# One decoder layer on eight cores: the own tokens' root by Ln and Exp, identity turnings spread over the wait, expert weights loaded before Q's

## The chip, the cores and the metric

The kernel runs on one Trainium2 chip, on all 8 NeuronCores at once. Each core runs the same program on its own part of the tokens, and the cores do not talk to each other. The metric is the device time in microseconds of the slowest core, taken as the median of several executions. A core has five engines that matter here, each with its own instruction queue: TensorE (PE in the rows), VectorE (DVE), ScalarE (ACT), GpSimd (POOL) and SyncE (SP, which only issues DMAs). An instruction waits at the head of its engine's queue until its semaphores are there, and everything behind it in that queue waits too.

## The reference, cut to what matters

The input x has 4 batches of 1024 tokens with 256 features. It is normalised once, and the result feeds both an attention with 16 heads of 128 and a feed-forward block; both are added to x.

```
def _layernorm(x, axis=-1, eps=1e-05):
    m = jnp.mean(x, axis=axis, keepdims=True)
    v = jnp.var(x, axis=axis, keepdims=True)
    return (x - m) / jnp.sqrt(v + eps)
...
xn = _layernorm(x, axis=-1)
x = x + attn(xn, Wq, Wk, Wv, Wo) + ffn(xn, gate_w, up_w, down_w, expert_weight, gamma, beta)
```

The attention is causal: `softmax(q k^T / sqrt(128)) v`, then `Wo`. The feed-forward is `square(relu(xn @ up_w)) @ down_w`, plus `xn @ expert_weight` times the sum of each token's two largest `xn @ gate_w`, and then a second layer norm with gamma and beta. What the change touches is the root `1 / sqrt(v + eps)` of the first layer norm, the loads of the first weights, and what TensorE does until the first normalised tokens arrive.

## The kernel before, in words

Each core owns 512 query tokens (four tiles of 128, called own) of one batch and needs the other 512 tokens of that batch (others) for keys and values. Every float32 product is made from three matmuls of two halves: `hi`, a copy rounded to fp32r, made by ScalarE, and `lo`, what the rounding left, made by VectorE or GpSimd (`low`, L468). So each weight tile and each activation tile must be split before TensorE can use it.

The order of the work is a list of steps written out by hand (PROLOGUE, then PERIOD for each head, then EPILOGUE). Each engine goes through the same list and issues what belongs to it; so a step's place in the list sets its place in each engine's queue. This change is all in the prologue, the first 20 us:

- SP issues the loads (L401 to L411): the own tokens in two parts, Q's and K's first weights `raw[0]` (L402), the expert and gate weights `eg_raw` (L403), the others' tokens, the up weights, V's weights and the mask.
- VectorE takes statistics of the own tokens (step `norm`, L819 and L825) and then, in `deviations_by_dve` (L381 to L394), the root of four numbers per partition: a first guess from the bits, and two Halley-like steps and a Newton-like step, 13 small instructions, most of them waiting for the one before (`link`). Then it scales own tiles 0, 2 and 3 (L841). Tile 1 is scaled by ScalarE (L734), which needs the `offset` made last.
- TensorE runs 44 turnings of an identity matrix (WARM_UP, L543) as soon as the identity is there, and then turns the four own tiles (step `xturn`, L557), each as soon as it is scaled. `warm` steps (L549) are single turnings of the identity at places in the list.
- ScalarE copies the turned tiles to `hi` (L698), VectorE makes their `lo` (L855).
- TensorE then multiplies: `expert` of own tile 0 (18 wide matmuls for tiles 1 to 3 come later), `qk` of head 0 (Q as step `qk 0 2`, the own keys as `qk 0 0`), and the rest. VectorE meanwhile takes the statistics of the others, their root, reads out `expert` (L871, L872), makes `qk_lo` (L861, L863) and scales the others' tiles 5 and 6 (L841 again, tile `w_raw_or_others`). TensorE turns these, and VectorE's `lo` of them (L855, `xT_lo`) releases `qk 0 1`, the keys of the others. Its first matmul, `ps<-xT_lo,w_hi`, is used below as a mark of where a core stands.
- GpSimd makes `lo` of Q's and K's weights (`split 0`, which then issues the next load into the same place, L465), of the expert's (`split 4`), and of the first part of the up weights (`split 5`), in the order of the list.

Of the kernel before, what the change touches and what calls it, by code (L numbers as in the profile page):

```python
# [1 line left out]

# [1 line left out]

# [6 lines left out]
ALU = mybir.AluOpType  # L11
ACT = mybir.ActivationFunctionType
# [25 lines left out]
TAIL = NT - 2  # L38
GROUP = 32
GROUPS = P // GROUP  # L40
WARM_UP = 44
POOL_LO = tuple(range(TAIL))
SLOTS = QT * (QT + 1) // 2

# [17 lines left out]


PROLOGUE = [
    ("split", 0, 0, "pool"), ("norm", 0, 0, None), ("scale", 0, 0, "dve"), ("split", 4, 0, "pool"), ("scale", 0, 2, "dve"),
    ("scale", 0, 1, "act"), ("scale", 0, 3, "dve"), ("xturn", 0, 0, 4), ("xturn", 0, 1, 1), ("xturn", 0, 2, 3), ("xturn", 0, 3, 5),
    ("split", 5, 0, "pool"), ("norm", 0, 1, None), ("warm", 0, 0, 2), ("expert", 0, 0, 1), ("split", 2, 0, "pool"), ("qk", 0, 2, 5),
    ("qk", 0, 0, 3), ("warm", 0, 1, 0), ("warm", 0, 2, 1), ("scale", 0, 7, "act"), ("scale", 0, 4, "act"), ("split", 5, 1, "pool"),
# [82 lines left out]
def layer_kernel(nc, x, x_own, w, up_w, down_w, eg_w, causal, gamma, beta, out):  # L151
    with ExitStack() as ctx:  # L152
# [46 lines left out]
        stats = sb("stats", [P, NT, 6])  # L199
        moments = sb("moments", [P, NT, 2])  # L200
        rstd, shifted, halved, tmp, tmp2 = (sb(n, [P, NT]) for n in ("rstd", "shifted_variance", "negated_half_of_it", "tmp", "tmp2"))
        guess, offset = sb("guess", [P, NT]), sb("negated_mean_by_rstd", [P, NT])
        top8, top2 = sb("top8", [P, QT, 8]), sb("top2", [P, QT])
        neg_max, prob_sum, prob_rcp = (sb(n, [P, 4 * QT]) for n in ("neg_max", "prob_sum", "prob_rcp"))
# [14 lines left out]
        s_wlo = [sem(f"weights_split{i}") for i in range(4)]  # L219
        s_pool, s_dve = sem("pool_chain"), sem("vector_chain")  # L220
        s_const = sem("constants_made")
        s_moments, s_rstd, s_offset = sem("moments_made"), sem("rstd_made"), sem("offset_made")
        s_eghi, s_eglo, s_uphi, s_uplo, s_dnhi, s_dnlo = (sem(n) for n in ("eg_hi", "eg_split", "up_hi", "up_split", "down_hi", "down_split"))
        s_uplo_pool = sem("up_split_by_pool")
# [130 lines left out]
        def deviations(engine, link, ts):  # L355
# [17 lines left out]
            link(engine.tensor_tensor(t, t, r, ALU.mult))  # L373
            return times_sum(r, t, 1.5 ** 2, r)

        def deviations_by_dve(dve, link, half):

            ts = slice(half * QT, half * QT + QT)
            h, t, s, u, again, made, var = (bank(SMALL_BANK, (7 * half + n) * NT, QT) for n in range(7))
            g, s2, r = guess[:, ts], tmp[:, ts], tmp2[:, ts]  # L380
            dve.tensor_scalar(h, moments[:, ts, 1], EPS, -0.5, ALU.add, ALU.mult)  # L381
            link(dve.tensor_scalar(var, moments[:, ts, 1], EPS, None, ALU.add))
            link(dve.tensor_scalar(g.bitcast(I32), var.bitcast(I32), -0.5, RSQRT_GUESS, ALU.mult, ALU.add))
            link(dve.tensor_tensor(t, h, g, ALU.mult))
            dve.tensor_tensor(s, t, g, ALU.mult)
            link(dve.tensor_tensor(s2, t, g, ALU.mult))
            link(dve.scalar_tensor_tensor(out=u, in0=s, scalar=5.0 / 3.0, in1=s2, op0=ALU.add, op1=ALU.mult))
            link(dve.scalar_tensor_tensor(out=r, in0=u, scalar=1.25, in1=g, op0=ALU.add, op1=ALU.mult))
            link(dve.scalar_tensor_tensor(out=again, in0=h, scalar=1.5 ** 3, in1=r, op0=ALU.mult, op1=ALU.mult))
            link(dve.tensor_tensor(u, again, r, ALU.mult))  # L390
            dve.scalar_tensor_tensor(out=made, in0=u, scalar=1.5 ** 2, in1=r, op0=ALU.add, op1=ALU.mult)
            dve.scalar_tensor_tensor(out=rstd[:, ts], in0=u, scalar=1.5 ** 2, in1=r, op0=ALU.add, op1=ALU.mult).then_inc(s_rstd, 1)
            dve.wait_ge(s_rstd, half + 1)
            dve.scalar_tensor_tensor(out=offset[:, ts], in0=made, scalar=-1.0, in1=moments[:, ts, 0], op0=ALU.mult, op1=ALU.mult).then_inc(s_offset, 1)  # L394
# [4 lines left out]
        def _(sp):  # L399
            for a in range(2):  # L400
                sp.dma_start(acc[:, 2 * a:2 * a + 2, :], x_own[:, 2 * a:2 * a + 2, :]).then_inc(s_own[a], 16)  # L401
            sp.dma_start(raw[0], w[0, 0]).then_inc(s_first[0], 16)  # L402
            sp.dma_start(eg_raw, eg_w).then_inc(s_eg, 16)  # L403
            for a in range(2):
                rest = x[BLOCK:P].rearrange("p (t a) d -> p a t d", a=2)[:, a]
                sp.dma_start(others[a * BLOCK:(a + 1) * BLOCK], rest).then_inc(s_others, 16)
# [40 lines left out]
        def _(pool):  # L447
# [30 lines left out]
            for kind, n, i, where in STEPS:  # L478
                if kind == "split":
# [6 lines left out]
                    elif where != "pool":  # L486
                        continue
                    elif n == EG:
                        pool.wait_ge(s_eghi, 1)
                        low(eg_flat[1], eg_raw, eg_flat[0]).then_inc(s_eglo, 1)  # L490
                    elif n == UP:
# [31 lines left out]
        def _(pe):  # L523
# [17 lines left out]

            for _ in range(WARM_UP):
                pe.transpose(bank(0, 0, P), ident[:, :], ident[:, :])  # L543
            for kind, n, i, where in STEPS:
                if kind == "warm":
                    if i == 0:
                        pe.wait_ge(s_moments, 1)
                    for _ in range(where):
                        pe.transpose(bank(0, 0, P), ident[:, :], ident[:, :])  # L549
                elif kind == "xturn":  # L550
# [143 lines left out]

        @block.scalar
        def _(act):
            def hi(dst, src, scale=1.0):
                return act.activation(dst, src, ACT.Copy, scale=scale)  # L698

            for kind, n, i, where in STEPS:  # L700
# [27 lines left out]
                elif kind == "xturn":  # L728
                    act.wait_ge(s_xt, i + 1)
                    hi(x_out(i, (xq_hi, xT_hi)), turned(i, where)).then_inc(s_xthi, 1)  # L730
                elif kind == "scale" and where == "act":

                    act.wait_ge(s_offset, i // QT + 1)
# [73 lines left out]
        @block.vector  # L807
        def _(dve):
            links = [0]

            def link(ins):

# [15 lines left out]
            for kind, n, i, where in STEPS:  # L828
                if kind == "norm":
# [6 lines left out]
                        statistics(x_tile(t), t)  # L836
                    take_moments(i * QT, i * QT + QT)
                    dve.wait_ge(s_moments, i + 1)
                    deviations_by_dve(dve, link, i)
                elif kind == "scale" and where == "dve":  # L840
                    dve.tensor_scalar(xn_tile(i), x_tile(i), moments[:, i, 0:1], rstd[:, i:i + 1], ALU.subtract, ALU.mult).then_inc(s_xn, 1)  # L841
                elif kind == "split" and where == "dve":
# [171 lines left out]
```

## Time and profile before

| | us |
|---|---|
| median of 3 runs | 298.62 |
| lowest and highest of them | 298.18, 298.69 |
| the profiled execution | 298.76 |
| its span (slowest core, number 7) | 297.0 |
| span of the other seven cores | 293.7 to 296.0 |
| TensorE busy on core 7 | 287.7 (97%) |
| VectorE, ScalarE, GpSimd busy on core 7 | 223.2, 186.4, 166.8 |

The span runs from a core's first to its last instruction; the profiled execution took 1.76 us more than the longest span. Each core has a trace of its own from the same execution, and rows of several cores are used below. Busy time says little by itself: on core 7 TensorE was busy in all of the 230 us between 60 and 290 but 0.31 us. "Granted clock" is the share of TensorE's full clock that the chip granted in a stretch: 1.00 is 2.4 GHz, 0.50 is 1.2 GHz.

### The profile page before, as it was taken

The numbers are of one execution on the slowest core, as the hardware profiler recorded it, in microseconds if no ns is written. First come the engines' busy times: TensorE is split into PE (matmuls) and PEld (weight loads), VectorE is DVE, ScalarE is ACT, GpSimd is POOL, SyncE is SP. The second block draws the span as 40 slices with busy tenths as digits, with TensorE's granted clock in tenths as the row PEclk, the third lists the DMA queues.
The fourth block names the chain that finished last, engine by engine and source line by source line (L and its number), as shares of the span: only waits on it lengthen the run. The fifth ranks groups of instructions, "written<-read, shape, count | busy, mean of one in ns | idle before, by whom it ended". The sixth has DMA issues, their size and how long they took to land.

```text
span 297.0 us, 5476 instructions; the slowest of 8 cores (293.7 to 297.0 us)
## 1 busy us (share of the span) xinstructions
PE 287.7 (97%) x1816; PEld 261.4 (88%) x1816; DVE 223.2 (75%) x491; ACT 186.4 (63%) x387; POOL 166.8 (56%) x182
## 2 busy tenths in 40 slices
PE   7599999999999999999999999999999999999995
PEld 7489999898989899898989898989898989898994
DVE  2986559658789779777977787868786868586784
ACT  1536755556666767575757585858475857676752
POOL 1542599338387868366845766395638571747010
PEclk9779999999999999999999999999999999999999
DMA  5976602442654455435443635164525251515101
GB/s 150 290 180 176 76 0 72 110 105 58 178 151 113 112 137 139 111 99 150 125 126 81 167 102 148 46 175 110 158 56 155 61 155 35 130 40 154 47 2 72
DMA packets 28732, 33.80 MB, mean 114 GB/s; under 512 B 8736, under 2 KB 25248, under 8 KB 28576
## 3 DMA queue, kind: packets, MB, share of 16 engines
q1 hardware_dynamic: 26464, 26.11, 33.8%
q0 software_dynamic: 2240, 7.34, 10.2%
q8 instruction: 15, 0.25, 0.4%
q14 instruction: 13, 0.11, 0.1%
HBM read 12.20 MB, written 0.52 MB: 43 GB/s over the span
## 4 chain that ended last, share of the span: by engine, by line
PE 93%; DVE 2%; DMA 2%; issue 1%; POOL 0%; ACT 0%; DVEq 0%; SPq 0%
PE ps L534 89%; PE ps L676 2%; DMA acc_y<-x_own 2%; DVE acc_y L841 1%; PE ps L642 1%; PE ps L557 1%; POOL up_or_pT L468 0%; ACT up_or_pT L698 0%; DVE acc_y L951 0%; DVE stats L819 0%; PE ps L549 0%; DVEq L152 0%; DVE up_or_pT L936 0%; DVE moments L825 0%; SPq L401 0%
## 5 line engine op out<-in xcount | busy, mean ns | idle before, releaser
L468 POOL TENSOR_TENSOR w_lo<-w_raw_or_others,w_hi 128x512 fp32r<-128x512 f32 x32 | 41.4, 1295 | 37.4 <-ACT w_hi L698 37.3
L468 POOL TENSOR_TENSOR up_or_pT<-xq_eg_or_moved,up_or_pT 128x512 fp32r<-128x512 f32 (+2 forms) x42 | 41.9, 1020 | 35.1 <-ACT up_or_pT L698 35.0
L774 ACT ACTIVATE prob_or_up_raw<-ps,neg_max 128x256 f32<-128x256 f32 (+1 forms) x64 | 50.6, 791 | 11.0 <-DVE neg_max L908 10.9
L908 DVE CUSTOM_DVE_ANT_0 ps<-ps,mask 128x256 f32<-128x256 f32 (+1 forms) x64 | 52.2, 835 | 5.5 <-PE ps L534 4.6
L468 POOL TENSOR_TENSOR up_or_pT<-down_or_moved,up_or_pT 128x512 fp32r<-128x512 f32 (+2 forms) x42 | 42.1, 1016 | 17.9 <-ACT up_or_pT L698 17.8
L698 ACT ACTIVATE qk_hi<-ps 128x512 fp32r<-128x512 f32 x48 | 28.5, 597 | 33.8 <-PE ps L534 32.5
L863 DVE TENSOR_TENSOR qk_lo<-ps,qk_hi 128x512 fp32r<-128x512 f32 x32 | 22.0, 689 | 25.3 <-ACT qk_hi L698 25.3
L534 PE MATMUL ps<-w_lo,xT_hi 128*128 128x256 f32 x128 | 37.4, 292 | 0.0
L534 PE MATMUL ps<-xT_lo,w_hi 128*128 128x512 f32 x92 | 36.3, 395 | 0.1
L534 PE MATMUL ps<-xT_hi,w_hi 128*128 128x512 f32 x92 | 36.4, 395 | 0.0
L534 PE MATMUL ps<-w_hi,xT_lo 128*128 128x256 f32 x128 | 36.3, 284 | 0.0
L534 PE MATMUL ps<-xT_hi,w_lo 128*128 128x512 f32 x92 | 36.2, 394 | 0.0
L534 PE MATMUL ps<-w_hi,xT_hi 128*128 128x256 f32 x128 | 36.0, 282 | 0.0
L921 DVE STREAM_TRANSPOSE blocks_or_down_raw<-prob_or_up_raw 128x512 f32<-128x512 f32 (+1 forms) x48 | 27.8, 606 | 8.8 <-ACT prob_or_up_raw L774 7.2
L534 PE MATMUL ps<-qk_hi,qk_lo 128*128 128x512 f32 (+1 forms) x96 | 34.3, 357 | 0.0
L534 PE MATMUL ps<-qk_hi 128*128 128x512 f32 (+1 forms) x96 | 34.2, 357 | 0.0
L534 PE MATMUL ps<-qk_lo,qk_hi 128*128 128x512 f32 (+1 forms) x96 | 34.2, 356 | 0.0
L534 PE MATMUL ps<-up_or_pT,v_or_hidden 128*128 128x256 f32 (+7 forms) x156 | 29.8, 317 | 0.1
L534 PE MATMUL ps<-up_or_pT,v 128*128 128x512 f32 (+5 forms) x144 | 29.6, 326 | 0.2 <-POOL up_or_pT L468 0.2
L698 ACT ACTIVATE up_or_pT<-xq_eg_or_moved 128x512 fp32r<-128x512 f32 (+2 forms) x48 | 23.3, 520 | 10.2 <-PE ps L534 9.8
L698 ACT ACTIVATE up_or_pT<-down_or_moved 128x512 fp32r<-128x512 f32 (+2 forms) x42 | 20.4, 520 | 11.6 <-PE ps L534 9.9
L951 DVE SCALAR_TENSOR_TENSOR acc_y<-ps,prob_rcp,acc_y 128x256 f32<-128x256 f32 x63 | 27.0, 469 | 0.9 <-PE ps L534 0.8
(124 smaller groups left out, 649.8 us busy)
## 6 DMA issues: line engine op xcount, KB each, us to landing
xq_eg_or_moved<-blocks_or_down_raw SPq DMA_DIRECT2D x128, 80.0 KB, 2.3
down_or_moved<-blocks_or_relu SPq DMA_DIRECT2D x112, 80.0 KB, 2.1
w_raw_or_others<-w POOLq DMA_DIRECT2D x28, 256.0 KB, 3.6
w_raw_or_others<-w SPq DMA_DIRECT2D x4, 256.0 KB, 8.2
prob_or_up_raw<-up_w SPq DMA_DIRECT2D x2, 512.0 KB, 8.7
blocks_or_down_raw<-down_w SPq DMA_DIRECT2D x1, 1024.0 KB, 7.4
acc_y<-x_own SPq DMA_DIRECT2D x2, 256.0 KB, 3.9
w_raw_or_others<-x SPq DMA_DIRECT2D x2, 256.0 KB, 7.6
```

Of the source, the lines that this page charges most:

```text
L468: return pool.tensor_tensor(dst, raw, high.bitcast(F32), ALU.subtract)
L534: mm = pe.matmul(dst, w_parts[a], m_parts[c], start=first and i == 0, stop=final and i == 2)
L557: mm = pe.transpose(bank(where, (k * len(tiles) + a) * P, P), xn_tile(t)[:, k * P:(k + 1) * P], ident[:, :])
L642: mm = pe.transpose(bank(where, t * P, P), prob_at(t)[:, i * P:(i + 1) * P], ident[:, :])
L676: mm = pe.matmul(bank(pieces[-1][0], OWN - queries, queries), v[:, h], seen, start=False, stop=a == 1)
L698: return act.activation(dst, src, ACT.Copy, scale=scale)
L774: act.activation(prob_at(i), sc_cols(i), ACT.Exp, bias=neg_max[:, at:at + 1], scale=-1.0, accum_out=prob_sum[:, at:at + 1]).then_inc(s_exp, 1)
L841: dve.tensor_scalar(xn_tile(i), x_tile(i), moments[:, i, 0:1], rstd[:, i:i + 1], ALU.subtract, ALU.mult).then_inc(s_xn, 1)
L863: ins = dve.tensor_tensor(qk_out(n, i, qk_lo), qk_in(n, i, where), h, ALU.subtract)
L908: dve.tensor_tensor_reduce(out=sc_cols(i), in0=sc_cols(i), in1=mask[:, S - 2 * P * (i + 1):S], scale=1.0, scalar=MASKED, op0=ALU.add, op1= ...
L921: ins = dve.transpose(blocks_of(n, gs, i), keys)
L951: ins = dve.scalar_tensor_tensor(out=acc[:, t, :], in0=bank(where, a * D, D), scalar=prob_rcp[:, at:at + 1], in1=acc[:, t, :], op0=ALU.mul ...
```

## The change

The own tokens' root is now made by two engines. ScalarE computes `Ln` of the variance (scaled by 2 to the -44, with eps as a bias from memory) and then `Exp` of minus half of it; VectorE improves that by one Newton step. One table set with both functions is named at ScalarE's start. The others' root stays as it was. The expert weights are loaded before Q's and K's, split first by ScalarE and by GpSimd, and GpSimd's part now waits until VectorE has scaled all three of its own tiles. TensorE's 44 turnings become 26, and 15 more follow in five runs, each behind a wait on VectorE's chain.

```diff
-WARM_UP = 44
+LN_SCALE = 2.0 ** -44
+WARM_UP = 26
+HOLD = ((2, 4), (4, 4), (5, 4), (6, 2), (7, 1))
...
 PROLOGUE = [
-    ("split", 0, 0, "pool"), ("norm", 0, 0, None), ("scale", 0, 0, "dve"), ("split", 4, 0, "pool"), ("scale", 0, 2, "dve"),
+    ("norm", 0, 0, None), ("split", 4, 0, "pool"), ("scale", 0, 0, "dve"), ("split", 0, 0, "pool"), ("scale", 0, 2, "dve"),
...
+        def own_log():
+            return tmp[:, 0:QT], guess[:, 0:QT]
+
+        def own_deviations(dve, link):
+            ts = slice(0, QT)
+            h, t, s, made = (bank(SMALL_BANK, n * NT, QT) for n in range(4))
+            g = own_log()[1]
+            link(dve.tensor_scalar(h, moments[:, ts, 1], EPS, -0.5, ALU.add, ALU.mult))
+            dve.wait_ge(s_root, 2)
+            link(dve.tensor_tensor(t, h, g, ALU.mult))
+            link(dve.tensor_tensor(s, t, g, ALU.mult))
+            dve.scalar_tensor_tensor(out=made, in0=s, scalar=1.5, in1=g, op0=ALU.add, op1=ALU.mult)
+            dve.scalar_tensor_tensor(out=rstd[:, ts], in0=s, scalar=1.5, in1=g, op0=ALU.add, op1=ALU.mult).then_inc(s_rstd, 1)
+            dve.wait_ge(s_rstd, 1)
+            dve.scalar_tensor_tensor(out=offset[:, ts], in0=made, scalar=-1.0, in1=moments[:, ts, 0], op0=ALU.mult, op1=ALU.mult).then_inc(s_offset, 1)
...
         def _(sp):
+            sp.dma_start(eg_raw, eg_w).then_inc(s_eg, 16)
             sp.dma_start(raw[0], w[0, 0]).then_inc(s_first[0], 16)
-            sp.dma_start(eg_raw, eg_w).then_inc(s_eg, 16)
...
                     elif n == EG:
+                        pool.wait_ge(s_xn, sum(step[0] == "scale" and step[2] < QT and step[3] == "dve" for step in STEPS))
                         pool.wait_ge(s_eghi, 1)
...
             for _ in range(WARM_UP):
                 pe.transpose(bank(0, 0, P), ident[:, :], ident[:, :])
+            for links, turnings in HOLD:
+
+                pe.wait_ge(s_dve, links)
+                for _ in range(turnings):
+                    pe.transpose(bank(0, 0, P), ident[:, :], ident[:, :])
             for kind, n, i, where in STEPS:
                 if kind == "warm":
-                    if i == 0:
-                        pe.wait_ge(s_moments, 1)
...
         def _(act):
+            act.preload_act_table_set("natural_log_exp_and_others")
...
+                elif (kind, i) == ("norm", 0):
+                    log, root = own_log()
+                    act.wait_ge(s_bias, 2)
+                    act.wait_ge(s_moments, 1)
+                    act.activation(log, moments[:, 0:QT, 1], ACT.Ln, bias=root_bias[:, 0:1], scale=LN_SCALE).then_inc(s_root, 1)
+                    act.wait_ge(s_root, 1)
+                    act.activation(root, log, ACT.Exp, bias=root_bias[:, 1:2], scale=-0.5).then_inc(s_root, 1)
...
         def _(dve):
             links = [0]
+            dve.memset(root_bias[:, 0:1], EPS * LN_SCALE).then_inc(s_bias, 1)
+            dve.memset(root_bias[:, 1:2], 0.5 * math.log(LN_SCALE)).then_inc(s_bias, 1)
...
-                    deviations_by_dve(dve, link, i)
+                    if i == 0:
+                        own_deviations(dve, link)
+                    else:
+                        deviations_by_dve(dve, link, i)
```

Three queues change their order. The first is ScalarE's, from the start to the first turned tile (`eg_loaded` and `first_weights_loaded0` are the arrivals of the expert's and of Q's and K's weights). Before:

```order
L698 ACT_TABLE_LOAD
L698 ACTIVATE w_hi<-w_raw_or_others 128x512 [waits first_weights_loaded0]
L698 ACTIVATE xq_eg_or_moved<-v_tail_or_eg_raw 128x528 [waits eg_loaded]
L734 ACTIVATE acc_y<-acc_y,negated_mean_by_rstd,rstd 128x256 [waits offset_made]
L698 ACTIVATE xq_eg_or_moved<-ps 128x2x128 [waits x_turned] x4
```

And now:

```order
L722 ACT_TABLE_LOAD
L762 ACTIVATE tmp<-moments,biases_of_log_and_exp 128x4 [waits moments_made,root_biases_made]
L764 ACTIVATE guess<-tmp,biases_of_log_and_exp 128x4 [waits first_root_by_act]
L725 ACTIVATE xq_eg_or_moved<-v_tail_or_eg_raw 128x528 [waits eg_loaded]
L725 ACTIVATE w_hi<-w_raw_or_others 128x512 [waits first_weights_loaded0]
L768 ACTIVATE acc_y<-acc_y,negated_mean_by_rstd,rstd 128x256 [waits offset_made]
L725 ACTIVATE xq_eg_or_moved<-ps 128x2x128 [waits x_turned] x4
```

The two small activations stand first, the two weight copies have changed places, and the scaling of own tile 1 still stands behind both. The second is GpSimd's, from the mask to the first split of the up weights. Before:

```order
L473 MEMSET mask 128x768
L468 TENSOR_TENSOR w_lo<-w_raw_or_others,w_hi 128x512 [waits weights_hi0,pool_chain]
L465 DMA w_raw_or_others<-w 128x512 [waits weights_split0]
L468 TENSOR_TENSOR xq_eg_or_moved<-v_tail_or_eg_raw,xq_eg_or_moved 128x528 [waits eg_hi]
L468 TENSOR_TENSOR up_or_pT<-prob_or_up_raw,up_or_pT 128x2x256 [waits up_hi]
```

And now:

```order
L494 MEMSET mask 128x768
L489 TENSOR_TENSOR xq_eg_or_moved<-v_tail_or_eg_raw,xq_eg_or_moved 128x528 [waits eg_hi,xn_made,pool_chain]
L489 TENSOR_TENSOR w_lo<-w_raw_or_others,w_hi 128x512 [waits weights_hi0]
L486 DMA w_raw_or_others<-w 128x512 [waits weights_split0]
L489 TENSOR_TENSOR up_or_pT<-prob_or_up_raw,up_or_pT 128x2x256 [waits up_hi]
```

The expert's split and that of Q's and K's weights, with the load behind it, have changed places, and the first of them waits for `xn_made` as well. The third is TensorE's, from the identity to the first turned tile. Before:

```order
L543 MATMUL ps<-ident 128x128 [waits constants_made]
L543 MATMUL ps<-ident 128x128 x43
L557 MATMUL ps<-ident,acc_y 128x128 [waits xn_made]
L557 MATMUL ps<-ident,acc_y 128x128
L557 MATMUL ps<-ident,acc_y 128x128 [waits xn_made_by_act]
```

And now:

```order
L565 MATMUL ps<-ident 128x128 [waits constants_made]
L565 MATMUL ps<-ident 128x128 x25
L570 MATMUL ps<-ident 128x128 [waits vector_chain]
L570 MATMUL ps<-ident 128x128 x3
L570 MATMUL ps<-ident 128x128 [waits vector_chain]
L570 MATMUL ps<-ident 128x128 x3
L570 MATMUL ps<-ident 128x128 [waits vector_chain]
L570 MATMUL ps<-ident 128x128 x3
L570 MATMUL ps<-ident 128x128 [waits vector_chain]
L570 MATMUL ps<-ident 128x128
L570 MATMUL ps<-ident 128x128 [waits vector_chain]
L582 MATMUL ps<-ident,acc_y 128x128 [waits xn_made]
```

Of 44 turnings 26 stay at the front, and 4, 4, 4, 2 and 1 come one after another behind VectorE's second, fourth, fifth, sixth and seventh linked instruction (two statistics, four statistics, and the first three of the Newton step).

## Rows read from the trace of the kernel before

**Rows 1.** All cores: span and mean granted TensorE clock

```profile
core 4: 296.0 us, clock 0.997
core 5: 293.7 us, clock 1.000
...
core 7: 297.0 us, clock 0.989
```

**Rows 2.** Core 7 by stretches: engines' busy us, then granted clock, DMA share, GB/s

```profile
10.00:15.00 5.00, 3.23 (x17) 3.00 (x18) 4.79 (x10) 2.69 (x7) 2.75 (x4) 0.65 0.93 303
15.00:20.00 5.00, 5.00 (x20) 4.00 (x19) 3.76 (x22) 1.16 (x3) 2.42 (x3) 0.67 0.80 168
```

**Rows 3.** Core 7, timeline: start, us, engine, line, instruction, [idle before <-releaser]

```profile
1.52 6.54 PE L543 MATMUL ps<-ident 128*128 128x128 f32 x44 [1.52 <-POOL ident L471]
...
7.07 0.38 DVE L825 BATCH_NORM_AGGREGATE moments<-stats 128x2 f32<-128x6 f32 x4
...
8.81 1.27 POOL L468 TENSOR_TENSOR w_lo<-w_raw_or_others,w_hi 128x512 fp32r<-128x512 f32 x1 [6.66 <-ACT w_hi L698]
9.20 0.64 ACT L698 ACTIVATE xq_eg_or_moved<-v_tail_or_eg_raw 128x528 fp32r<-128x528 f32 x1 [0.54 <-DMA v_tail_or_eg_raw<-eg_w]
...
9.48 0.16 DVE L394 SCALAR_TENSOR_TENSOR negated_mean_by_rstd<-ps,moments 128x4 f32<-128x4 f32 x1
9.56 3.02 DVE L841 TENSOR_SCALAR acc_y<-acc_y,moments,rstd 128x256 f32<-128x256 f32 x3
9.75 0.59 ACT L734 ACTIVATE acc_y<-acc_y,negated_mean_by_rstd,rstd 128x256 f32<-128x256 f32 x1
...
11.12 1.32 POOL L468 TENSOR_TENSOR xq_eg_or_moved<-v_tail_or_eg_raw,xq_eg_or_moved 128x528 fp32r<-128x528 f32 x1
...
13.79 0.43 DVE L855 TENSOR_TENSOR xq_eg_or_moved<-ps,xq_eg_or_moved 128x256 fp32r<-128x256 f32 x1 [0.20 <-ACT xq_eg_or_moved L698]
...
19.27 2.43 PE L534 MATMUL ps<-xq_eg_or_moved 128*128 128x264 f32 x18
...
24.24 0.48 PE L534 MATMUL ps<-xT_lo,w_hi 128*128 128x512 f32 x1
```

**Rows 4.** Core 4, timeline of the same stretch

```profile
9.57 1.05 DVE L841 TENSOR_SCALAR acc_y<-acc_y,moments,rstd 128x256 f32<-128x256 f32 x3
...
9.71 0.65 ACT L698 ACTIVATE xq_eg_or_moved<-v_tail_or_eg_raw 128x528 fp32r<-128x528 f32 x1 [1.73 <-DMA v_tail_or_eg_raw<-eg_w]
10.26 0.59 ACT L734 ACTIVATE acc_y<-acc_y,negated_mean_by_rstd,rstd 128x256 f32<-128x256 f32 x1
...
10.75 0.36 ACT L698 ACTIVATE xq_eg_or_moved<-ps 128x256 fp32r<-128x256 f32 x1
...
11.79 1.09 DVE L855 TENSOR_TENSOR xq_eg_or_moved<-ps,xq_eg_or_moved 128x256 fp32r<-128x256 f32 x3 [0.22 <-ACT xq_eg_or_moved L698]
...
13.10 0.40 PE L534 MATMUL ps<-xq_eg_or_moved,w_hi 128*128 128x512 f32 x1
...
16.10 0.60 ACT L698 ACTIVATE qk_hi<-ps 128x512 fp32r<-128x512 f32 x1 [0.59 <-PE ps L534]
...
18.32 1.68 DVE L841 TENSOR_SCALAR w_raw_or_others<-w_raw_or_others,moments,rstd 128x256 f32<-128x256 f32 x2
18.55 1.30 POOL L468 TENSOR_TENSOR up_or_pT<-prob_or_up_raw,up_or_pT 128x512 fp32r<-128x512 f32 x1 [1.21 <-ACT up_or_pT L698]
...
22.56 0.47 PE L534 MATMUL ps<-xT_lo,w_hi 128*128 128x512 f32 x1
```

**Rows 5.** Core 5, timeline of the same stretch

```profile
11.36 1.08 DVE L855 TENSOR_TENSOR xq_eg_or_moved<-ps,xq_eg_or_moved 128x256 fp32r<-128x256 f32 x3 [0.22 <-ACT xq_eg_or_moved L698]
...
17.89 0.72 DVE L841 TENSOR_SCALAR w_raw_or_others<-w_raw_or_others,moments,rstd 128x256 f32<-128x256 f32 x2
18.59 1.27 POOL L468 TENSOR_TENSOR up_or_pT<-prob_or_up_raw,up_or_pT 128x512 fp32r<-128x512 f32 x1 [1.82 <-ACT up_or_pT L698]
...
21.20 0.47 PE L534 MATMUL ps<-xT_lo,w_hi 128*128 128x512 f32 x1
```

More of the change, by code:

```diff
@@ L1 @@
 from contextlib import ExitStack
+import math
 import numpy as np
@@ L201, in layer_kernel @@
         rstd, shifted, halved, tmp, tmp2 = (sb(n, [P, NT]) for n in ("rstd", "shifted_variance", "negated_half_of_it", "tmp", "tmp2"))
+        root_bias = sb("biases_of_log_and_exp", [P, 2])
         guess, offset = sb("guess", [P, NT]), sb("negated_mean_by_rstd", [P, NT])
@@ L221, in layer_kernel @@
         s_const = sem("constants_made")
+        s_bias, s_root = sem("root_biases_made"), sem("first_root_by_act")
         s_moments, s_rstd, s_offset = sem("moments_made"), sem("rstd_made"), sem("offset_made")
```

## The prediction, made before the change was timed

> **What bounds the kernel now.** I read the table of cores first, because the metric is the slowest of eight [rows 1]. Core 7 ends last, at 297.0 us; core 4 follows at 296.0; core 5 is the quickest at 293.7. Core 7 alone has a granted clock well under 1. So I asked where the three part, and took the timelines of the first 25 us. The mark is the first matmul on the others' keys: it starts at 24.24 on core 7, 22.56 on core 4 and 21.20 on core 5 [rows 3 to 5]. From the mark to the end it is 297.0 - 24.24 = 272.8, 296.0 - 22.56 = 273.4 and 293.7 - 21.20 = 272.5 us. Behind the mark all cores take the same time within a microsecond: TensorE is the bound there, nothing of the change lies there, and what a core wins before the mark it keeps. The whole question is when the slowest core reaches the mark.
>
> Two stretches lead to it. The first ends with the last `lo` of the own tiles on VectorE: 13.79 + 0.43 = 14.22 on core 7, 11.79 + 1.09 = 12.88 on core 4, 11.36 + 1.08 = 12.44 on core 5. The second goes from there to the mark: 10.02, 9.68 and 8.76 us.
>
> What sets the first stretch differs by core. On core 7 it is VectorE's three scalings: 3.02 us, where core 4 needs 1.05 for the same three [rows 3, 4]. GpSimd was at `w_lo` from 8.81 to 10.08 and at the expert's `lo` from 11.12 to 12.44 meanwhile; on core 4 no such run falls into the scalings. On core 4 it is ScalarE: after 1.73 us of idling for the expert weights it copies them at 9.71, and only then scales own tile 1, from 10.26 to 10.85, while VectorE was done at 10.62 [rows 4]. TensorE turns tile 1 before tiles 2 and 3, so all wait for that.
>
> **The change part by part, on core 7.** *Root.* Before, from the moments' end (7.07 + 0.38 = 7.45) to the first scaling at 9.56 it is 2.11 us for 13 instructions with 11 waits, 0.19 a link. New: a copy of 512 columns takes 0.60 and of 256 columns 0.36 [rows 4], so 0.12 is fixed; scale and bias from memory make 0.59 out of 0.36, 0.115 each. `Ln` and `Exp` on four columns with one bias from memory come to 0.24 each. Three hand-overs at 0.11 (9.64 to 9.75, VectorE to ScalarE [rows 3]), then four links at 0.19: 7.45 + 0.33 + 0.48 + 0.76 = 9.02, **0.54 earlier**. Ends: both activations for nothing, 1.0 earlier; both at the whole 0.59, 0.2 later. The nearest row is that of ScalarE's own 256 columns, less the columns, hence 0.24. The table load at the start stays one, beside the first transfers; VectorE's two fills lie in its idle time before 3.4. The `w_hi` copy that stood ahead on ScalarE now stands behind these two, and it could not start before 8.0 to 9.7 anyway.
>
> *GpSimd.* The expert's `lo` waits for all three scalings, and Q's `lo` stands behind it. So nothing of GpSimd can run beside them, and they take core 4's 1.05: **1.97 less**, ending at 9.02 + 1.05 = 10.07 in place of 12.58. I see no reason for either end to be far from that. Behind it: expert's `lo` 1.32, to 11.4; Q's `lo` 1.27, to 12.7; then the next load's issue. On core 4 Q's first matmul came at 13.10 [rows 4], so 0.4 us of cover is left; without it Q's product slips by what is missing, and VectorE, which reads it only after the others' root, would not notice a few tenths.
>
> *Loads.* The expert's and Q's weights change places on SP's queue. The one that arrives second now is Q's. On ScalarE its copy (0.64 by the expert's, as wide within 3%) again stands ahead of the scaling of tile 1. So what the expert's arrival set before, Q's arrival sets now: on core 7 the scaling stays at 9.75 to 10.34. Ends: arrival 0.3 later, or so early that VectorE's 10.07 decides, 0.3 earlier on core 7 and 0.8 on core 4. Neither row shows the order changing the second arrival, so I take nothing.
>
> *The first stretch on core 7.* The later of 10.07 and 10.34 decides: of 2.5 us won on VectorE 0.3 is lost to ScalarE. From the start of ScalarE's scaling to the last `lo` core 4 took 12.88 - 10.26 = 2.62 us; so 9.75 + 2.62 = 12.37, **1.85 earlier** than 14.22.
>
> *The second stretch.* It is VectorE's: the others' statistics and root (unchanged), Q's and K's `lo`, then two scalings. On core 4 these took 1.68 us because GpSimd's `lo` of the up weights began at 18.55, between them; on core 5 it began at 18.59, with the second about done, and they took 0.72 [rows 4, 5]. The Trainium skill's page "SBUF — State Buffer", section "SBUF: two separate sides", says that VectorE in its two-port forms and GpSimd take a shared port pair as an exclusive lock for a whole instruction. By that rule, with which the trace agrees (1.68 against 0.72), the collision moves rather than goes: core 7's mark would come at 22.05, and by core 5's row at 21.1, the slowest core being the same by both. By rows alone: ScalarE goes to the up weights only after Q's and K's `hi`, so with these earlier the split comes earlier against VectorE. I take core 4's 9.68 for every core, not core 5's 8.76; that keeps 0.9 us as the low end.
>
> *Turnings.* 26 of them take 26 x 6.54 / 44 = 3.9 us at core 7's mean, and the other 15 follow before 8.8, when VectorE's chain passes; the first scaled tile comes at about 9.4. They cost nothing as work. What they do for the clock: on core 7 it stood at 0.65 and 0.67 of full (1.2 GHz for part of it) from 10 to 20 us [rows 2], after TensorE had done next to nothing since 1.52 + 6.54 = 8.06. There the second stretch took 10.02, 0.34 more than core 4's. I take the clock as held, and 9.68.
>
> **Sum.** Core 7: 12.37 + 9.68 = 22.05 for 24.24, so a span of 297.0 - 2.2 = 294.8. But then core 4 is the slowest: its first stretch waits for the second weights in both kernels, its second pays the collision in both. Its 296.0 stays. The slowest core goes from 297.0 to 296.0: **1.0 us less**, not 2.2. The profiled execution took 298.76, 1.76 over its span; 296.0 + 1.76 = 297.8. It lies 0.14 above the median of 298.62, so I say **297.7**. A measurement of this kernel tells about 0.2% from no change, 0.6 us: faster is under 298.0, slower over 299.2.
>
> **The rivals.**
> *Second weights set it everywhere.* Core 7's collisions may be this execution's; in others the slowest core may be one like core 4 whose second weights came half a microsecond later. That core wins nothing: 298.4. For it: core 4 is only 1.0 behind and rests on an arrival. Against: the three runs shown lie within 0.5 us of one another and of the profiled one, as if something like core 7 were nearly always there. Chance 0.27.
>
> *The clock is lost.* Between the last short run at about 8.8 and tile 1 at 10.9 core 4's TensorE would have one tile to turn; before, it ran identities longer. Place: the own turnings, expert tile 0 and the twelve products of Q and K. Price: as on core 7, +0.34, or 298.1, still faster or the same; if the low level lasts through the 18 matmuls of expert tiles 1 to 3 too, which took 2.43 at full clock [rows 3], they take as much again, and TensorE had no wait left there on core 7: 296.0 + 0.34 + 2.43 + 1.76 = 300.5. It decides for slower from +1.45 on, some 2.2 us longer at the low level than core 7 had. I put this case at 299.6 and 0.13. The Trainium skill's page "TensorE: Matmul & The Clock Gate", section "What's actually happening", has the low level as the default that only activity lifts, which speaks against cutting the opening run from 44 to 26; no row here shows 26.
>
> *No collision on core 4.* If the up weights' split comes late enough there, 0.9 less: cores at 295.2 decide, 297.0. Chance 0.08, for the order of arrival on core 5 was a matter of 0.02 us.
>
> **How the numbers follow.** The forecast has 0.52, with 297.2 to 298.2 as its own range: arrivals by 0.3 either way and the next cores. Faster: 0.52 + 0.08 less the 0.04 of the forecast that falls above 298.0, so 0.56. Same: 0.27 + 0.04 = 0.31. Slower: 0.13. The range goes from 296.9 to 299.1, which takes in the first rival and the mild end of the clock's.
>
> **What would show it.** Right: three own scalings at about 1.05 us on every core; ScalarE's scaling of tile 1 just behind the copy of Q's weights, idling before it for their DMA; the mark of the slowest core near 22.6; 272.4 to 273.4 us behind it. Wrong: a granted clock of 0.5 in the products of Q and K; the own scalings released by something else; the mark on core 4-like cores before 21.8, which would mean that the second weights no longer decide; a tail over 273.5.

## The result, and the profile after the change

The changed kernel takes 297.06 us (median of 6 runs, 296.81 to 297.44); the kernel before, on the same chip, 298.34 (297.84 to 298.69). The ratio is 0.9956, 95% interval [0.9943, 0.997]: **faster by 0.4%**, 1.28 us, where the prediction had 0.9. On a second chip the same two kernels gave 297.41 and 298.85, ratio 0.9953 [0.9935, 0.9972]. Medians and ratios, here and below, leave out the executions of over 310 us, in which some cores had a mean granted clock of 0.83 to 0.93.

The profiled execution took 296.88, 1.78 over its longest span. The table of cores:

```profile
core 2: 295.1 us, clock 0.997
...
core 4: 292.0 us, clock 1.000
...
core 7: 293.7 us, clock 0.994
```

Core 7 is the second quickest now, and core 2 ends last. Core 2's timeline, beside [rows 3, 4]:

```profile
5.68 0.38 DVE L861 BATCH_NORM_AGGREGATE moments<-stats 128x2 f32<-128x6 f32 x4
6.16 0.30 ACT L762 ACTIVATE tmp<-moments,biases_of_log_and_exp 128x4 f32<-128x4 f32 x1 [4.16 <-DVE moments L861]
6.49 0.30 ACT L764 ACTIVATE guess<-tmp,biases_of_log_and_exp 128x4 f32<-128x4 f32 x1
...
7.57 0.16 DVE L395 SCALAR_TENSOR_TENSOR negated_mean_by_rstd<-ps,moments 128x4 f32<-128x4 f32 x1
7.65 1.05 DVE L880 TENSOR_SCALAR acc_y<-acc_y,moments,rstd 128x256 f32<-128x256 f32 x3
...
8.85 1.31 POOL L489 TENSOR_TENSOR xq_eg_or_moved<-v_tail_or_eg_raw,xq_eg_or_moved 128x528 fp32r<-128x528 f32 x1 [6.70 <-DVE acc_y L880]
9.41 0.63 ACT L725 ACTIVATE w_hi<-w_raw_or_others 128x512 fp32r<-128x512 f32 x1 [1.87 <-DMA w_raw_or_others<-w]
9.95 0.58 ACT L768 ACTIVATE acc_y<-acc_y,negated_mean_by_rstd,rstd 128x256 f32<-128x256 f32 x1
...
10.59 0.88 PE L582 MATMUL ps<-ident,acc_y 128*128 128x128 f32 x6 [1.60 <-ACT acc_y L768]
...
11.48 1.09 DVE L894 TENSOR_TENSOR xq_eg_or_moved<-ps,xq_eg_or_moved 128x256 fp32r<-128x256 f32 x3 [0.22 <-ACT xq_eg_or_moved L725]
...
18.01 1.68 DVE L880 TENSOR_SCALAR w_raw_or_others<-w_raw_or_others,moments,rstd 128x256 f32<-128x256 f32 x2
18.23 1.31 POOL L489 TENSOR_TENSOR up_or_pT<-prob_or_up_raw,up_or_pT 128x512 fp32r<-128x512 f32 x1 [1.56 <-ACT up_or_pT L725]
...
22.25 0.47 PE L556 MATMUL ps<-xT_lo,w_hi 128*128 128x512 f32 x1
```

Read it downwards. The three own scalings take 1.05 (on all eight cores), and GpSimd's expert split starts only when they are over. They end at 8.70, but ScalarE has idled 1.87 us for Q's weights, copies them at 9.41 and scales tile 1 at 9.95; TensorE, which turned tile 0 at 8.61, stands idle 1.60 us for it. The last own `lo` ends at 11.48 + 1.09 = 12.57, 2.62 after ScalarE's start on tile 1, as on core 4 before; this 2.62 is there on all eight cores, within 0.01. In the second stretch GpSimd's up split begins inside VectorE's two scalings of the others, which take 1.68: 22.25 - 12.57 = 9.68, the row of core 4 again. The tail is 295.1 - 22.25 = 272.85.

Core 4 is the other case:

```profile
9.74 1.09 DVE L894 TENSOR_TENSOR xq_eg_or_moved<-ps,xq_eg_or_moved 128x256 fp32r<-128x256 f32 x3 [0.22 <-ACT xq_eg_or_moved L725]
...
16.27 0.73 DVE L880 TENSOR_SCALAR w_raw_or_others<-w_raw_or_others,moments,rstd 128x256 f32<-128x256 f32 x2
...
17.18 1.29 POOL L489 TENSOR_TENSOR up_or_pT<-prob_or_up_raw,up_or_pT 128x512 fp32r<-128x512 f32 x1
...
19.56 0.47 PE L556 MATMUL ps<-xT_lo,w_hi 128*128 128x512 f32 x1
```

Its Q weights came early (first stretch over at 10.83), the up split begins behind the scalings, these take 0.73 and the second stretch 8.73. Core 7 shows a third. Its stretches (busy us of PE, PEld, DVE, ACT, POOL, then granted clock, DMA share, GB/s) and its timeline:

```profile
10.00:15.00 5.00, 4.72 (x20) 3.92 (x19) 4.46 (x22) 2.31 (x6) 3.58 (x4) 0.66 0.89 277
15.00:20.00 5.00, 5.00 (x40) 4.74 (x39) 4.32 (x16) 3.58 (x7) 2.70 (x3) 1.00 0.55 122
```

```profile
10.43 1.09 DVE L894 TENSOR_TENSOR xq_eg_or_moved<-ps,xq_eg_or_moved 128x256 fp32r<-128x256 f32 x3 [0.22 <-ACT xq_eg_or_moved L725]
...
17.51 0.73 DVE L880 TENSOR_SCALAR w_raw_or_others<-w_raw_or_others,moments,rstd 128x256 f32<-128x256 f32 x2
18.45 1.27 POOL L489 TENSOR_TENSOR up_or_pT<-prob_or_up_raw,up_or_pT 128x512 fp32r<-128x512 f32 x1 [1.72 <-ACT up_or_pT L725]
...
21.07 0.47 PE L556 MATMUL ps<-xT_lo,w_hi 128*128 128x512 f32 x1
```

The clock was at 0.50 from 11.2 to 14.6, over most of Q's and K's products. Their `hi` on ScalarE came later, so the up split behind them came later too and missed the scalings: 21.07 - 11.52 = 9.55. The low level cost a little less than the collision that it prevented. Core 1 did the same (9.57). Core 7 before had missed the collision in the same way, at 0.50 from 11.5 to 18.3:

```profile
20.68 0.73 DVE L841 TENSOR_SCALAR w_raw_or_others<-w_raw_or_others,moments,rstd 128x256 f32<-128x256 f32 x2
21.63 1.27 POOL L468 TENSOR_TENSOR up_or_pT<-prob_or_up_raw,up_or_pT 128x512 fp32r<-128x512 f32 x1 [3.90 <-ACT up_or_pT L698]
```

### The profile page after: what moved, and what is told of

It reads as the page before. It is cut to its first block, busy times and chain, and to the rows that moved or that the text cites. A ratio compares the mean times of both kernels' runs of the same rounds, so it can differ in the third digit from the quotient of the medians.

```text
span 295.1 us, 5469 instructions; the slowest of 8 cores (292.0 to 295.1 us)
## 1 busy us (share of the span) xinstructions
PE 286.5 (97%) x1813; PEld 260.0 (88%) x1813; DVE 221.2 (75%) x486; ACT 187.6 (64%) x389; POOL 166.8 (57%) x182
## 3 DMA queue, kind: packets, MB, share of 16 engines
q0 software_dynamic: 2240, 7.34, 11.2%
## 4 chain that ended last, share of the span: by engine, by line
PE 91%; DVE 3%; DMA 2%; ACT 1%; issue 1%; POOL 0%; SPq 0%; DVEq 0%
PE ps L556 87%; DMA w_raw_or_others<-w 2%; PE ps L701 2%; PE ps L667 1%; DVE w_raw_or_others L880 1%; DVE stats L855 0%; POOL up_or_pT L489 0%; DVE xq_eg_or_moved L894 0%; PE ps L582 0%; ACT up_or_pT L725 0%; DVE acc_y L990 0%; SPq L422 0%; ACT w_hi L725 0%; DVE qk_lo L902 0%; DVE qk_lo L900 0%
```

## The experiments

The claim: the own scalings are freed by GpSimd's wait; then the arrival of Q's weights sets the slowest core's first stretch, and the collision with the up split its second. The rivals: the new root makes the gain; the turnings make it; the wait or the new order alone makes it. In the table "own scalings" are VectorE's three, "others' scalings" its two behind them, and the second stretch goes from the last own `lo` to the mark. "Low" counts the cores that show a granted clock of 0.50 between 10 and 20 us; the four columns before the last are read from all eight cores of one execution each.

| kernel | ratio to before, 95% | own scalings | others' scalings | second stretch | low | slowest span |
|---|---|---|---|---|---|---|
| changed | 0.9956 [0.9943, 0.997] | 1.05 | 0.73 to 1.68 | 8.73 to 9.68 | 2 | 295.1 |
| changed, second chip | 0.9953 [0.9935, 0.9972] | 1.05 | 0.73 to 1.68 | 8.73 to 9.68 | 2 | 295.2 |
| e1 | 0.9982 [0.9963, 1.0001] | 1.05 to 3.11 | 0.72 to 1.79 | 8.73 to 9.80 | 5 | 296.7 |
| e2 | 1.0018 [1.0002, 1.0033] | 1.05 | 0.73 | 8.73 to 11.80 | 6 | 297.0 |
| b1 | 1.004 [1.0025, 1.0055] | 1.05 | 0.73 | 9.22 to 13.51 | 6 | 297.7 |
| e3 | 0.9953 [0.9937, 0.997] | 1.05 | 0.73 to 1.74 | 8.97 to 9.74 | 4 | 295.3 |
| e4 | 0.9965 [0.9946, 0.9984] | 1.05 | 0.73 to 1.68 | 8.73 to 9.69 | 3 | 295.3 |
| e6 | 0.9959 [0.9942, 0.9976] | 1.05 | 0.72 to 0.73 | 8.71 to 9.56 | 3 | 296.1 |
| e9 | 0.9959 [0.9946, 0.9972] | 1.05 | 1.68 | 9.67 to 9.69 | 0 | 295.3 |
| e8 | 0.9936 [0.9917, 0.9956] | 1.05 | 0.73 | 8.72 to 8.73 | 0 | 294.5 |
| e5 | 0.9931 [0.9908, 0.9954] | 1.05 | 0.72 to 1.68 | 9.21 to 11.09 | 0 | 295.1 |
| e5 again | 0.9931 [0.9911, 0.995] | 1.05 | 0.73 | 9.22 to 11.44 | 2 | 296.0 |
| e7 | 0.9944 [0.9918, 0.9969] | 1.05 | 0.72 to 0.73 | 9.20 to 9.58 | 0 | 294.4 |

**e1, without GpSimd's wait.**

```diff
                     elif n == EG:
-                        pool.wait_ge(s_xn, ...)
                         pool.wait_ge(s_eghi, 1)
```

> The changed kernel without GpSimd's wait for the own scalings. Theory A (the win is that GpSimd no longer runs beside VectorE's own scalings): the three scalings take 2.0 us or more again on most cores and 3 on a late one, but much of that hides behind ScalarE's scaling of tile 1; the slowest core loses 0.3 to 1.0 us against the change, a ratio to the kernel before of 0.997 to 0.999. Theory B (the win is an earlier arrival of the weights after the loads changed places), theory C (the shorter root) and theory D (TensorE's clock): the ratio stays at 0.9956 within 0.001.

The slowest core's timeline:

```profile
9.36 3.11 DVE L879 TENSOR_SCALAR acc_y<-acc_y,moments,rstd 128x256 f32<-128x256 f32 x3
9.40 1.32 POOL L489 TENSOR_TENSOR xq_eg_or_moved<-v_tail_or_eg_raw,xq_eg_or_moved 128x528 fp32r<-128x528 f32 x1 [7.25 <-ACT xq_eg_or_moved L724]
...
10.68 1.32 POOL L489 TENSOR_TENSOR w_lo<-w_raw_or_others,w_hi 128x512 fp32r<-128x512 f32 x1
...
23.99 0.47 PE L555 MATMUL ps<-xT_lo,w_hi 128*128 128x512 f32 x1
```

Both splits fall into the scalings: 3.11 for three, on six of eight cores 2.89 or more. The first stretch of this core lasts to 14.19, as on core 7 before [rows 3]. The interval of the ratio includes 1. On the same chip all five executions (297.52 to 298.51) lie above all eight of e3 (296.82 to 297.27), which has the wait and differs from the changed kernel only in the root. So with the new order in place the wait carries more than half of the gain.

**e2 and b1, the wait without the new order.** In e2 the loads, copies and splits go back to Q's first, and the wait stands before Q's split, now the first. b1 is the kernel before with that wait and nothing else of the change.

```diff
                         if where == "pool":
+                            if n == 0:
+                                pool.wait_ge(s_xn, ...)
                             split_low(0, n)
```

> The changed kernel with Q's and K's weights loaded, copied and split first again, GpSimd's wait for the own scalings moved to the split that now comes first. Theory A: the second arrival gates ScalarE's scaling as before and nothing is lost but a few tenths at the expert's split, 0.9956 to 0.997. Theory B: the second arrival goes from 7.7 to 9.4 us back to 9.2 to 9.8 us, every core loses about 0.7 us, 0.998.

> The kernel before with one line more: GpSimd waits for the own scalings before its first split; order of the loads, root and turnings as before. Theory A: the own scalings take 1.05 us on every core, the expert's split comes a microsecond later and holds expert tile 0 a little, and most of the win is there: a ratio of 0.9955 to 0.9975. Theories B, C and D: nothing is won, 0.999 to 1.001, or something is lost by the later splits.

Both came out slower than the kernel before, which for e2 neither theory had, though the scalings took 1.05 everywhere. One core of e2:

```profile
9.31 1.26 POOL L489 TENSOR_TENSOR w_lo<-w_raw_or_others,w_hi 128x512 fp32r<-128x512 f32 x1 [7.16 <-DVE acc_y L881]
...
10.88 0.70 POOL L486 DMA_DIRECT2D w_raw_or_others<-w  x1 [0.31 <-POOL w_lo L489]
...
11.61 1.31 POOL L489 TENSOR_TENSOR xq_eg_or_moved<-v_tail_or_eg_raw,xq_eg_or_moved 128x528 fp32r<-128x528 f32 x1
13.06 1.66 PE L557 MATMUL ps<-xq_eg_or_moved 128*128 128x264 f32 x6 [1.48 <-POOL xq_eg_or_moved L489]
...
24.26 0.47 PE L557 MATMUL ps<-xT_lo,w_hi 128*128 128x512 f32 x1
```

Behind the waiting instruction stand Q's split, the issue of the next load (0.31 of waiting and 0.70) and only then the expert's split, on which TensorE's next step depends: expert tile 0 starts at 13.06, where core 2 of the changed kernel has it at 11.96 and does not wait for GpSimd. Six cores drop to the low level (this one from about 12 to past 18.5), and there one of Q's and K's products starts every 0.43 us in place of 0.23. So the wait and the new order need each other: the changed kernel without the wait 0.9982, without the order 1.0018, with both 0.9956; the wait as the only change 1.004.

The mean granted clock of each core, measured in every execution, shows more of what the order does. In the traces a mean of 0.994 goes with 0.50 for about 3.4 us (core 7 of the changed kernel) and 0.989 with nearly 7 (core 7 before). In the kernel before, the core that ended last had 0.989 or less in 41 of 67 executions on three chips. In the changed kernel no core had it in any of 12, and none had it in the 46 executions of e1, e3, e4, e6, e8 and e9, which keep the new order. In e2 and b1, with the old order, some core had it in 11 of 12 and in 11 of 11. So the long low level went with the old order, whether GpSimd waits or not. Where such a core came last its loss is part of the gain (1.30 us on core 7, see below); how much of the median it makes, and why the low level lasts twice as long in the old order, is not shown.

**e3, the old root.** ScalarE's two functions are gone and `own_deviations` is replaced by `deviations_by_dve`.

```diff
-                    if i == 0:
-                        own_deviations(dve, link)
-                    else:
-                        deviations_by_dve(dve, link, i)
+                    deviations_by_dve(dve, link, i)
```

> The changed kernel with VectorE's old root for the own tokens, no Ln and Exp (the table set stays named at the start). Theories A, B and D: the scalings start 0.5 us later but ScalarE's scaling of tile 1 still ends last, so nothing is lost: 0.9956 within 0.001. Theory C: 0.5 us are lost, 0.9973.

From the moments to the first scaling it is 2.11 again in place of 1.59, and the ratio is that of the changed kernel. The half microsecond is real and buys nothing that the ratio shows: on seven of eight cores tile 1 waits for ScalarE's second copy either way (on core 1, whose tokens came late, it waited for the root).

**e4, the 44 turnings at the front.**

```diff
-WARM_UP = 26
-HOLD = ((2, 4), (4, 4), (5, 4), (6, 2), (7, 1))
+WARM_UP = 44
+HOLD = ()
```

> The changed kernel with 44 turnings at the start and none behind. Theories A, B and C: the same, 0.9956 within 0.001. Theory D: slower by 0.3 to 1 us, 0.997 to 0.999, with a granted clock of 0.5 on more cores than the two of the changed kernel (cores 1 and 7, from 11.5 and 11.0 us on).

Three cores at the low level where the changed kernel had two; the intervals overlap. The spread turnings are worth at most little, and the long opening run does not hold the clock either.

**e6, e9 and e8, collision and clock apart.** In e6 GpSimd's second up split waits for the others' scalings. In e9 TensorE turns the identity 8 times more between own tiles 0 and 1, where it idled. e8 has both edits.

```diff
                     elif n == UP:
+                        if i == 1:
+                            pool.wait_ge(s_xn, ...)
...
-    ... ("xturn", 0, 0, 4), ("xturn", 0, 1, 1), ...
+    ... ("xturn", 0, 0, 4), ("warm", 0, 4, 8), ("xturn", 0, 1, 1), ...
```

> The changed kernel with GpSimd's second split of the up weights waiting until VectorE has scaled the others' tiles. If that collision costs 0.95 us of the second stretch, as core 4 against core 5 of the kernel before had it (9.68 against 8.76), all cores take 8.7 to 8.8 us there and the slowest wins 0.7 to 0.95 us more: 0.9925 to 0.9935. If the up weights' later split then holds TensorE, or the collision was a sign of something else: under 0.3 us more.

> The changed kernel with the 8 turnings between own tiles 0 and 1 alone. Theory: the clock is held on every core, but the cores that had lost it (1 and 7 in the changed kernel's trace) meet GpSimd's up split again: scalings 1.68, second stretch 9.67 in place of 9.55; the ratio stays at that of the changed kernel, 0.995 to 0.9965. Rival (a lost clock costs the slowest core something in most executions): 0.993 to 0.995. Second rival (the turnings delay tile 1's): first stretch longer than ScalarE's start on tile 1 plus 2.62, ratio over 0.997.

> As the kernel whose up weights' split waits, and TensorE also turns the identity 8 times between own tiles 0 and 1, where it idled for 1.1 to 1.6 us. Theory (that kernel won little because three cores lost the clock in the products of Q and K, which gave back what the missing collision saved): the granted clock stays at full on every core, the others' scalings take 0.72, the second stretch 8.7 to 8.75 on all, the slowest core's span 294.3 to 294.8, ratio 0.992 to 0.9945. Rival (the gap between tiles 0 and 1 is not what the clock falls for): some cores at a granted clock of 0.50 between 11 and 16 us, a second stretch of 8.9 to 9.6 there, ratio 0.9955 to 0.997.

e6 missed: the scalings took 0.73 on all cores and the second stretch 8.72 where the clock held, but three cores lost it and took 8.92, 9.30 and 9.56, and the time did not move. The slowest of them, core 0, also got Q's weights late (copy at 10.76, first stretch to 13.90). e9 and e8 take the clock out. Core 4 of e9, then core 4 of e8:

```profile
9.08 1.04 PE L574 MATMUL ps<-ident 128*128 128x128 f32 x8
...
18.12 1.68 DVE L880 TENSOR_SCALAR w_raw_or_others<-w_raw_or_others,moments,rstd 128x256 f32<-128x256 f32 x2
18.35 1.31 POOL L489 TENSOR_TENSOR up_or_pT<-prob_or_up_raw,up_or_pT 128x512 fp32r<-128x512 f32 x1 [1.28 <-ACT up_or_pT L725]
```

```profile
9.05 1.04 PE L576 MATMUL ps<-ident 128*128 128x128 f32 x8
...
17.55 0.73 DVE L882 TENSOR_SCALAR w_raw_or_others<-w_raw_or_others,moments,rstd 128x256 f32<-128x256 f32 x2
...
18.38 1.27 POOL L489 TENSOR_TENSOR up_or_pT<-prob_or_up_raw,up_or_pT 128x512 fp32r<-128x512 f32 x1 [1.86 <-DVE w_raw_or_others L882]
```

With the clock held on all eight cores (e9) the collision is on all eight: 1.68, second stretch 9.67 to 9.69, and the changed kernel's ratio. With the wait as well (e8) it is 8.72 to 8.73 on all eight. Neither edit alone moves the ratio: with e9 the collision is on every core, with e6 the clock is still lost on some. Together they take 0.95 from the stretch of every core that had the collision. The ratio fell to 0.9936 (median 296.97, where e9 had 297.47 on the same chip), which is 0.50 and less than the 0.95, and its interval still touches those of e9 and the changed kernel: the stretches are shown, the gain in time is not clear of the noise.

The turnings are not always free: on core 0 of e9, where Q's weights came early, tile 1 was scaled at 8.64 and turned only at 9.52, behind them. And 0.3 of what is missing in e8's time goes at the end of the program. VectorE's last additions and GpSimd's last one on core 5, in the changed kernel and then in e6:

```profile
289.94 1.47 DVE L990 SCALAR_TENSOR_TENSOR acc_y<-ps,prob_rcp,acc_y 128x256 f32<-128x256 f32 x3
...
290.17 0.73 POOL L537 TENSOR_TENSOR acc_y<-acc_y,blocks_or_relu 128x256 f32<-128x256 f32 x1 [8.09 <-ACT blocks_or_relu L725]
```

```profile
290.54 1.48 DVE L992 SCALAR_TENSOR_TENSOR acc_y<-ps,prob_rcp,acc_y 128x256 f32<-128x256 f32 x3
...
291.06 0.73 POOL L539 TENSOR_TENSOR acc_y<-acc_y,blocks_or_relu 128x256 f32<-128x256 f32 x1 [8.38 <-DVE acc_y L992]
```

GpSimd starts 0.23 behind VectorE in the one and 0.52 in the other, and the last store goes out behind it. The same 0.5 is there in e7 and e8, and 0.23 in e9. Why one more wait at 18 us changes an addition at 290 is open.

**e5 and e7, tile 1 ahead of Q's copy.** In e5 the step that copies and splits Q's weights moves behind the turnings of the own tiles; e7 has e6's wait too. A second pair of runs has the changed kernel and e5 on one chip.

```diff
-    ("norm", 0, 0, None), ("split", 4, 0, "pool"), ("scale", 0, 0, "dve"), ("split", 0, 0, "pool"), ("scale", 0, 2, "dve"),
+    ("norm", 0, 0, None), ("split", 4, 0, "pool"), ("scale", 0, 0, "dve"), ("scale", 0, 2, "dve"),
...
+    ("split", 0, 0, "pool"),
```

> The changed kernel with ScalarE's copy of Q's and K's weights moved behind the scaling of own tile 1 and the copies of the turned tiles. If the second arrival sets the first stretch through that copy, as the prediction has it, the scaling starts behind the expert's copy (near 8.0 us in place of 8.2 to 10.0), the first stretch ends near 10.7 us in place of 11.8 to 12.6, and the slowest core wins 0.8 to 1.5 us more: 0.991 to 0.993. If something else sets it (the others' tokens, the arrival of the expert's weights): under 0.4 us more, 0.994 to 0.9956.

> Both of the last two edits. If the two stretches add up: 1.5 to 2.4 us less than the changed kernel, 0.988 to 0.991, the mark of the slowest core near 20 us and 272.4 to 273 us behind it. If the tail grows when the mark comes early, because loads that start at fixed times are then late: less than the two apart.

> The changed kernel as it is, beside the next one on the same chip. Expected as before: ratio 0.994 to 0.997, own scalings 1.05 on every core, the first stretch 2.62 after ScalarE's start on own tile 1.

> The changed kernel with ScalarE's copy of Q's and K's weights behind the own tiles, beside the changed kernel on the same chip. Theory (the second weights no longer hold tile 1, so the slowest core wins what they cost it beyond VectorE's scalings): 0.5 to 1.0 us below the changed kernel's median, ratio 0.991 to 0.9945. Rival (the others' late tokens or Q's later products set the slowest core instead): within 0.3 us of the changed kernel.

Core 6 of the second run of e5:

```profile
7.89 0.60 ACT L769 ACTIVATE acc_y<-acc_y,negated_mean_by_rstd,rstd 128x256 f32<-128x256 f32 x1 [0.44 <-DVE negated_mean_by_rstd L396]
...
9.84 0.64 ACT L726 ACTIVATE w_hi<-w_raw_or_others 128x512 fp32r<-128x512 f32 x1
...
10.44 0.96 PE L557 MATMUL ps<-xq_eg_or_moved 128*128 128x264 f32 x6 [0.79 <-POOL xq_eg_or_moved L490]
...
19.80 0.47 PE L557 MATMUL ps<-xT_lo,w_hi 128*128 128x512 f32 x1
```

ScalarE scales tile 1 as soon as VectorE's `offset` is there, and the first stretch ends at 10.55 on this core. It has the lowest ratio of the study, both times: 296.25 us, and 296.67 beside 297.41 for the changed kernel on the same chip, 0.74 less as the theory had it; the intervals of the ratios to before overlap a little ([0.9911, 0.995] and [0.9935, 0.9972]). What limits it next is, in each profile, a single core. In the first run core 3's others' tokens arrived at 12.79 and it met the collision (second stretch 11.09); in the second core 3 lost the clock from 11.5 to past 18 (11.44). e7 brought the slowest mark down to 21.08 in its profile, but its tails are 273.1 to 273.8, and it is no better than e5. In the second run of the changed kernel the 2.62 is there on seven cores within 0.03; core 1 lost the clock at 11.1, ahead of turning tile 1, and took 3.06.

## Why the prediction was right, point by point

- **Bound, and the way the slowest core changes.** Right. The slowest core went from one with collided own scalings to one that waits for the second weights and pays the collision of the second stretch: 12.57 + 9.68 + 272.85 = 295.1, where the sum had 12.88 + 9.68 + 273.4 = 296.0. e1 shows the first link, e5 the second, the stretches of e8 against e9 the third. One loss of core 7 before is missing from this account, the low clock: its mark of 24.24 is 12.37, 1.85 for the collided scalings, 8.72 for a second stretch with neither loss (e8) and 1.30 for the clock. The change took away both losses and let in the collision for 0.96. One sign of being wrong was badly chosen: the mark came before 21.8 on seven of eight cores, yet on all eight ScalarE waited for Q's weights by DMA and scaled tile 1 0.53 to 0.54 after starting on them; they only came earlier than on core 4 before.
- **The size.** 1.28 won, 0.9 predicted from the median. Two terms were taken from core 4 as they stood: its first stretch was 0.31 too long for the slowest core that came, its tail 0.55. Arrivals differ by more than that from one execution to the next: Q's copy starts between 7.68 and 9.41 in the changed kernel's profile, and between 8.52 and 10.27 in that of its second run. The longest spans of twelve runs of the changed kernel are 295.0 to 296.3, so the predicted 296.0 lies at the upper end of what occurs.
- **Root.** 0.54 predicted, 2.11 - 1.59 = 0.52 measured. `Ln` and `Exp` took 0.30 each, not 0.24, and the hand-overs and links were shorter by as much. The prediction lost 0.3 us of VectorE's gain behind ScalarE's copy; e3 shows that the 0.52 goes there on seven of eight cores.
- **GpSimd.** 1.97 predicted on core 7, 1.05 in place of 3.02 measured. What the prediction did not see is that its own change of order is what makes the wait affordable: it costed the queue behind the wait (Q's `lo`, 0.4 of cover) in the new order and found it hidden, which is right, but priced the new order of loads by itself at nothing. e2 puts 0.6% on it (1.0018 against 0.9956).
- **Second stretch.** 9.68 for every core was right for five of eight. Two lost the clock and took 9.55 to 9.57, one had no collision and took 8.73. The Trainium skill's page "SBUF — State Buffer", section "SBUF: two separate sides", has the shared port pair as an exclusive lock for a whole instruction; the runs agree, the same two scalings taking 1.68 on eight cores of e9 and 0.73 on eight of e8, where only the start of GpSimd's split differs.
- **Turnings and clock.** The step "I take the clock as held" failed on cores 1 and 7, without harm: the low level replaced the collision there. What went is the long low level of core 7 before, with the new order of loads and splits, to which the prediction gave nothing. The price of 0.34 for the rival "the clock is lost" was mis-sized: it was 10.02 less a 9.68 that holds the collision, and core 7 before had none (its two scalings of the others took 0.73). Against the 8.72 of e8 the low level alone cost it 1.30. The 0.34 is that less the 0.96 of the collision, so the sum holds only because core 4's 9.68 was taken whole; in the second stretch of e6 the low level costs 0.2 to 0.8, and in e2 up to 3.1, where TensorE is held up as well. The Trainium skill's page "TensorE: Matmul & The Clock Gate", section "What's actually happening", by which only activity lifts the low level, spoke against the shorter opening run; e4, with all 44 at the front, lost the clock on three cores, and e9's 8 in the later gap held it on all of its profile, so activity counts as the page says, but it is the place that mattered here and not the length of the opening.
- **Rival "second weights set it everywhere".** Its mechanism is what the changed kernel now shows, yet the gain was there on both chips. That a core with collided own scalings set the end in nearly every execution of the kernel before, as the prediction read from the close runs, was traced in one execution only. In 41 of 67 the last core had a mean clock as low as core 7's; e1, with collided scalings on seven cores of its profile and no such clock in any execution, came out at 0.9982.

## What to carry to other kernels

Where one resource's wait is taken away, read which instruction ends last next, on the slowest core and not on the one with the ugliest rows: core 7's span fell by 3.3 us between the profiles, the metric by 1.3. A wait that frees one engine delays everything queued behind it, so put first in that queue what the next engine needs soonest (the same wait came with a ratio of 1.0018 in one order and 0.9956 in the other). Two losses that mostly exclude each other, like this clock and this collision (core 1 of e1 had both, 0.50 from 11.4 to 14.8 and 1.79), have to be removed together; an experiment on either alone can show nothing.

## What the runs showed of the hardware that was not expected

- A drop to the low level can pay: at 0.50 for 3.4 us, core 7's second stretch was 9.55 against 9.68 on cores at full clock, since the later products moved GpSimd's split out of VectorE's way.
- How long TensorE idled does not by itself tell whether the clock falls: in the changed kernel core 2 idled 1.60 us before tile 1 and kept full clock, core 7 idled 1.15 (and 0.36 ahead of tile 0) and lost it at 11.2. Eight turnings of 1.04 us in that gap kept it on sixteen cores of two profiles; over all executions 10 of 136 cores of e8 and e9 have a mean of 0.994 or less, against 34 of 96 of the changed kernel.
- `Ln` and `Exp` on four columns with a bias from memory take 0.30 each, where a copy of 256 columns takes 0.36 and one of 512 takes 0.60. By the copies, 0.24 for 256 columns, four columns are worth less than 0.01 (an estimate), so nearly all of the 0.30 does not depend on their number.
